# A two-layer graph network on one core: early gathers, the order of layer 0's last node pairs, and layer 1's last edge group in halves

## The diff under test

Four things. (1) Two slots instead of four are gathered in the prologue. (2) In layer 0 the sums of edges and degrees are accumulated ahead of the sum of x, and at its end the phases of the last two pairs are put in another order. (3) The half of `table` that holds x1 @ W1 is multiplied first and stored on a semaphore of its own; `b1` moves to the other half; `q_parts` is stored by the sync queue at the end, and GpSimd waits for `table` alone. (4) Layer 1's last group goes through TensorE, VectorE and ScalarE in two halves of four tiles, and `x_beta` is computed ahead of the wait for the sum.

```diff
+HALF = TILES // 2
-EARLY = 4
+EARLY = 2
 def pe_products0(pe, t):
+    hs = ps_hs[:, 0:PN]
+    pe.wait_ge(cut_edges, t + 1)
+    nc.tensor.matmul(hs, wbT, n_e[:, :], start=True, stop=False)
+    nc.tensor.matmul(hs, b_msg_row, n_deg[:, :], start=False, stop=False)
     pe.wait_ge(cut, t + 1)
-    if there(t - 1):
-        pe.wait_ge(parts, t)
-    hs = ps4[0][:, 0:PN]
-    nc.tensor.matmul(hs, waT, n_x[:, :], start=True, stop=False)
-    nc.tensor.matmul(hs, wbT, n_e[:, :], start=False, stop=False)
-    nc.tensor.matmul(hs, b_msg_row, n_deg[:, :], start=False, stop=True).then_inc(prod, 1)
+    nc.tensor.matmul(hs, waT, n_x[:, :], start=False, stop=True).then_inc(prod, 1)
 def dve_norm0(dve, t):
     if there(t - 1):
-        dve.wait_ge(tab_out, 2 * DMA * t)
+        dve.wait_ge(tab_out, DMA * t)
 def pe_pq0(pe, t):
     pe.wait_ge(x1_cp, t + 1)
     if there(t - 1):
         pe.wait_ge(p_cp, t)
+        pe.wait_ge(parts, t)
     for v in range(2):
-        x1_v, cols = x1T[:, BN * v:BN * (v + 1)], slice(v * D, (v + 1) * D)
-        nc.tensor.matmul(ps4[0][0:BN, cols], x1_v, w1_sb[:, D:2 * D], start=True, stop=True)
-        nc.tensor.matmul(ps4[3][0:BN, cols], x1_v, w1_sb[:, 0:D], start=True, stop=False)
-        last = nc.tensor.matmul(ps4[3][0:BN, cols], ones[0:1, 0:BN], b1_row, start=False, stop=True)
+        last = nc.tensor.matmul(ps4[3][0:BN, v * D:(v + 1) * D], x1T[:, BN * v:BN * (v + 1)], w1_sb[:, 0:D],
+                                start=True, stop=True)
+    last.then_inc(p_ready, 1)
+    for v in range(2):
+        cols = slice(v * D, (v + 1) * D)
+        nc.tensor.matmul(ps4[0][0:BN, cols], x1T[:, BN * v:BN * (v + 1)], w1_sb[:, D:2 * D], start=True, stop=False)
+        last = nc.tensor.matmul(ps4[0][0:BN, cols], ones[0:1, 0:BN], b1_row, start=False, stop=True)
     last.then_inc(pq, 1)
 def act_store0(act, t):
-    act.wait_ge(pq, t + 1)
+    act.wait_ge(p_ready, t + 1)
 ...
     act.dma_start(pair_rows(table, t), tab_blk[:, :, :]).then_inc(tab_out, DMA)
-    act.wait_ge(parts, t + 1)
-    act.dma_start(pair_rows(q_parts, t), q_blk[:, :, :]).then_inc(tab_out, DMA)
+def store_q0(eng, t):
+    eng.wait_ge(parts, t + 1)
+    eng.dma_start(pair_rows(q_parts, t), q_blk[:, :, :]).then_inc(q_out, DMA)
 def dve_first1(dve, t):
+    dve.wait_ge(x1_in, DMA * (t + 1))
+    nc.vector.tensor_tensor(x_beta[:, :, :], x_blk[:, :, :], beta_bc, ALU.add).then_inc(ln1, 1)
     dve.wait_ge(sum_tr, t + 1)
-    dve.wait_ge(x1_in, DMA * (t + 1))
     nc.vector.tensor_tensor(z[:, :, :], ...)
-    nc.vector.tensor_tensor(x_beta[:, :, :], x_blk[:, :, :], beta_bc, ALU.add).then_inc(ln1, 1)
-def tables_stored(eng):
-    eng.wait_ge(tab_out, PAIRS * 2 * DMA)
+def table_stored(eng):
+    eng.wait_ge(tab_out, PAIRS * DMA)
 # end of dve_layer0
-    for u in range(SLOTS):
+    for u in range(SLOTS - 1):
         step(TURNS - 1, u)
-    sums(TURNS - 1, SLOTS - 1)
+    sums(TURNS - 1, SLOTS - 2)
+    last_edge_sums()
+    dve_sum0(dve, PAIRS - 2)
+    dve_norm0(dve, PAIRS - 2)
+    last_x_sum()
+    dve_sum0(dve, PAIRS - 1)
+    dve_norm0(dve, PAIRS - 1)
     dve_parts0(dve, PAIRS - 2)
-    for phase in (dve_sum0, dve_norm0, dve_parts0):
-        phase(dve, PAIRS - 1)
+    dve_parts0(dve, PAIRS - 1)
 # end of pe_layer0
-    for u in range(SLOTS):
+    for u in range(SLOTS - 2):
         step(TURNS - 1, u)
+    edge_sums(TURNS - 1, SLOTS - 2)
+    edge_sums(TURNS - 1, SLOTS - 1).then_inc(edges_summed, 1)
+    pe_x0(pe, PAIRS - 2)
+    pe_products0(pe, PAIRS - 2)
+    x_sums(TURNS - 1, SLOTS - 2)
+    pe_mix0(pe, PAIRS - 2)
+    pe.wait_ge(acc_edges, 1)
+    x_sums(TURNS - 1, SLOTS - 1)
+    pe_turn0(pe, PAIRS - 2)
+    pe_x0(pe, PAIRS - 1, final=True)
+    pe_products0(pe, PAIRS - 1)
+    pe_mix0(pe, PAIRS - 1)
     pe_pq0(pe, PAIRS - 2)
-    pe_x0(pe, PAIRS - 1, final=True)
-    for phase in (pe_products0, pe_mix0, pe_turn0, pe_pq0):
-        phase(pe, PAIRS - 1)
+    pe_turn0(pe, PAIRS - 1)
+    pe_pq0(pe, PAIRS - 1)
 # end of act_layer0
+    act.wait_ge(acc_edges, 1)
+    act_cut_edges0(act, PAIRS - 1)
     act_x0(act, PAIRS - 1)
     act.wait_ge(acc0, G)
     act_cut0(act, PAIRS - 1)
+    act_products0(act, PAIRS - 1)
     act_store0(act, PAIRS - 2)
-    for phase in (act_products0, act_turn0, act_store0):
-        phase(act, PAIRS - 1)
+    act_turn0(act, PAIRS - 1)
+    act_store0(act, PAIRS - 1)
 # start of sp_layer1
-    tables_stored(sp)
+    store_q0(sp, PAIRS - 2)
+    store_q0(sp, PAIRS - 1)
+    table_stored(sp)
+    sp.wait_ge(q_out, PAIRS * DMA)
 # end of dve_layer1
     dve_second1(dve, PAIRS - 2)
-    dve_logits(dve, SLOTS - 1, G - 1, 2)
+    dve_logits(dve, SLOTS - 1, G - 1, 2, range(HALF))
     sums(TURNS - 1, SLOTS - 2)
-    weigh(TURNS - 1, SLOTS - 1)
+    weigh(TURNS - 1, SLOTS - 1, 0)
+    dve_logits(dve, SLOTS - 1, G - 1, 2, range(HALF, TILES))
+    weigh(TURNS - 1, SLOTS - 1, 1)
     dve_third1(dve, PAIRS - 2)
     sums(TURNS - 1, SLOTS - 1)
 # end of pe_layer1
+    for u in range(SLOTS - 1):
+        step(TURNS - 1, u)
+    pre_activation(TURNS - 1, SLOTS - 1, 0)
+    pe_turn1(pe, PAIRS - 2)
+    pre_activation(TURNS - 1, SLOTS - 1, 1)
+    summed(TURNS - 1, SLOTS - 2)
     summed(TURNS - 1, SLOTS - 1)
```

More of the change, by code:

```diff
@@ L183, in build @@
         ps_side = bank("ps_side")
+        ps_hs = bank("ps_hs")
         ld_dst, ld_par, memset_ok, iota_ok, acc_zero = (sem(n) for n in ("ld_dst", "ld_par", "memset_ok", "iota_ok", "acc_zero"))
@@ L193, in build @@
         x_tr, x_cp, cut, prod, prod_cp, mix = (sem(n) for n in ("x_tr", "x_cp", "cut", "prod", "prod_cp", "mix"))
-        x1_tr, x1_cp, pq, p_cp, parts = (sem(n) for n in ("x1_tr", "x1_cp", "pq", "p_cp", "parts"))
-        q_split, ln0, ln1, tab_out = (sem(n) for n in ("q_split", "ln0", "ln1", "tab_out"))
+        x1_tr, x1_cp, p_ready, pq, p_cp, parts = (sem(n) for n in ("x1_tr", "x1_cp", "p_ready", "pq", "p_cp", "parts"))
+        q_split, ln0, ln1, tab_out, q_out = (sem(n) for n in ("q_split", "ln0", "ln1", "tab_out", "q_out"))
+        edges_summed, acc_edges, cut_edges = sem("edges_summed"), sem("acc_edges"), sem("cut_edges")
+        gath_end = sem("gath_end")
         cleared = sem("cleared")
@@ L373, in sp_x_pair, with act_cut_edges0, act_cut0 @@
                 sp.dma_start(x_blk[:, :, :], pair_rows(x, t)).then_inc(x_in, DMA)
-        def act_cut0(act, t):
+        def act_cut_edges0(act, t):
             if there(t - 1):
                 act.wait_ge(mix, t)
-            for to, of, n in ((n_x, acc_x, D), (n_e, acc_e, D), (n_deg, acc_deg, 1)):
+            for to, of, n in ((n_e, acc_e, D), (n_deg, acc_deg, 1)):
                 last = nc.scalar.copy(to[0:n, :], of[0:n, bass.ds(PN * t, PN)])
-            last.then_inc(cut, 1)
+            last.then_inc(cut_edges, 1)
+        def act_cut0(act, t):
+            nc.scalar.copy(n_x[:, :], acc_x[:, bass.ds(PN * t, PN)]).then_inc(cut, 1)
         def pe_x0(pe, t, final=False):
@@ L401, in pe_products0 @@
         def pe_products0(pe, t):
+            hs = ps_hs[:, 0:PN]
+            pe.wait_ge(cut_edges, t + 1)
+            nc.tensor.matmul(hs, wbT, n_e[:, :], start=True, stop=False)
+            nc.tensor.matmul(hs, b_msg_row, n_deg[:, :], start=False, stop=False)
             pe.wait_ge(cut, t + 1)
-            if there(t - 1):
-                pe.wait_ge(parts, t)
-            hs = ps4[0][:, 0:PN]
-            nc.tensor.matmul(hs, waT, n_x[:, :], start=True, stop=False)
-            nc.tensor.matmul(hs, wbT, n_e[:, :], start=False, stop=False)
-            nc.tensor.matmul(hs, b_msg_row, n_deg[:, :], start=False, stop=True).then_inc(prod, 1)
+            nc.tensor.matmul(hs, waT, n_x[:, :], start=False, stop=True).then_inc(prod, 1)
         def act_products0(act, t):
             act.wait_ge(prod, t + 1)
-            nc.scalar.copy(turned[:, 0:PN], ps4[0][:, 0:PN]).then_inc(prod_cp, 1)
+            nc.scalar.copy(turned[:, 0:PN], ps_hs[:, 0:PN]).then_inc(prod_cp, 1)
         def pe_mix0(pe, t):
+            if there(t - 1):
+                pe.wait_ge(x1_cp, t)
             for v in range(2):
@@ L481, in dve_parts0 @@
             if there(t - 1):
-                dve.wait_ge(tab_out, 2 * DMA * t)
+                dve.wait_ge(q_out, DMA * t)
             nc.vector.tensor_copy(hi, q).then_inc(q_split, 1)
@@ L491, in act_store0 @@
         def act_store0(act, t):
-            act.wait_ge(pq, t + 1)
+            act.wait_ge(p_ready, t + 1)
             if there(t - 1):
-                act.wait_ge(tab_out, 2 * DMA * t)
+                act.wait_ge(tab_out, DMA * t)
             nc.scalar.copy(tab_blk[:, :, D:2 * D], ps4[3][0:BN, 0:2 * D].rearrange("p (v d) -> p v d", v=2)).then_inc(p_cp, 1)
@@ L514, in pe_turn1 @@
             if there(t - 1):
-                pe.wait_ge(ln1, LN1_STEPS * (t - 1) + 1)
+                pe.wait_ge(ln1, LN1_STEPS * (t - 1) + 2)
             for v in range(2):
@@ L562, in accumulate, with dve_logits @@
```

(76 more changed lines are left out.)

## The program it belongs to

```python
# N = 6250 nodes, E = 106250 edges sorted by dst, D = 128, all float32
# layer 0: a linear message per edge, mean over the edges of each node, linear + relu
msg = concat([x[src], edge_attr]) @ W_msg.T + b_msg
h   = segment_sum(msg, dst) / max(deg, 1)
x1  = layernorm(x + relu(concat([x, h]) @ W_app.T + b_app))
# layer 1: a sigmoid weight per edge, weighted sum over the edges of each node
w   = sigmoid(relu(concat([x1[src], x1[dst]]) @ W1 + b1) @ W2 + b2)
agg = segment_sum(w[:, None] * x1[src], dst)
out = layernorm(x1 + layernorm(x1 + agg) * gamma + beta)
```

## Where the time went without the edit

| | before |
|---|---|
| median of 3 runs | 2181.16 us (2178.41 to 2184.42) |
| the profiled execution: its time, its span | 2181.37 us, 2179.5 us |
| busy: PE / DVE / POOL | 1546.4 (71%) / 1333.6 (61%) / 1592.2 us (73%) |
| layer 0 gathers, POOL L205 | 832, 953 ns each, 792.8 us busy; idle before them 266.5 us, of it "issue" 250.8 us |
| layer 1 gathers, POOL L804 | 832, 960 ns each, 798.4 us busy; idle before them 285.4 us, of it "issue" 245.5 us |
| chain that ended last | POOL 45%, PE 21%, issue 18%, DMA 10%, DVE 2% |

### Its profile

The page is one execution under the profiler, slowest core; times in us unless marked ns, Lnnn a source line. Parts: engine busy times, 40 slices in busy tenths (PEclk is TensorE's granted clock), DMA queues, the critical chain, the costliest instruction groups (busy, mean ns, idle before and its releaser), DMA issues.

```text
span 2179.5 us, 38681 instructions
## 1 busy us (share of the span) xinstructions
PE 1546.4 (71%) x10412; PEld 1373.2 (63%) x10412; DVE 1333.6 (61%) x5925; ACT 130.0 (6%) x322; POOL 1592.2 (73%) x1672
## 2 busy tenths in 40 slices
PE   1877777877788678678756777767677677776764
PEld 1766666666667566566546666666666666665764
DVE  2855665656656665666336566676666566666666
ACT  3000000000000000000010000000000000000000
POOL 5777777777777777777377777777777777777772
PEclk9877877778867896886768888888888888888887
DMA  3444443444444444444255555555555555555551
GB/s 97 141 115 109 130 122 111 130 113 111 131 112 118 124 121 117 116 121 113 63 137 144 148 146 145 146 145 147 146 146 147 144 149 145 142 148 146 148 140 51
DMA packets 190065, 279.26 MB, mean 128 GB/s; under 512 B 78083, under 2 KB 123290, under 8 KB 190027
## 3 DMA queue, kind: packets, MB, share of 16 engines
q0 software_dynamic: 66560, 163.68, 28.0%
q1 hardware_dynamic: 103774, 100.66, 16.0%
q10 hardware_dynamic: 19693, 14.48, 2.3%
HBM read 263.98 MB, written 14.69 MB: 128 GB/s over the span
## 4 chain that ended last, share of the span: by engine, by line
POOL 45%; PE 21%; issue 18%; DMA 10%; DVE 2%; POOLq 0%; SPq 0%; ACT 0%; DVEq 0%; ACTq 0%
POOL ring L205 28%; POOL ring L804 18%; PE ps L894 8%; DMA ring<-table,src_slot 7%; PE ps L896 4%; PE ps_agg L692 4%; PE ps_agg L907 3%; DMA ring<-in_x_dram,src_slot 2%; DMA x_blk<-in_x_dram 1%; DVE S L861 0%; PE ps L471 0%; DMA src_slot<-in_src_dram 0%; PE ps L473 0%; PE ps L392 0%; PE ps L393 0%
## 5 line engine op out<-in xcount | busy, mean ns | idle before, releaser
L804 POOL DMA_INDIRECT ring<-table,src_slot x832 | 798.4, 960 | 285.4 <-issue 245.5
L205 POOL DMA_INDIRECT ring<-in_x_dram,src_slot x832 | 792.8, 953 | 266.5 <-issue 250.8
L692 PE MATMUL ps_agg<-S,ring 128*128 128x128 f32 x3328 | 528.3, 329 | 248.2 <-DMA ring<-in_x_dram,src_slot 211.9
L894 PE MATMUL ps<-ring,ident 128*128 128x128 f32 x1664 | 485.0, 383 | 292.9 <-DMA ring<-table,src_slot 274.1
L692 PEld LDWEIGHTS ps_agg<-S,ring 128*128 128x128 f32 x3328 | 496.9, 239 | 286.8 <-DMA ring<-in_x_dram,src_slot 229.2
L894 PEld LDWEIGHTS ps<-ring,ident 128*128 128x128 f32 x1664 | 346.2, 258 | 310.6 <-issue 216.7
L573 DVE SCALAR_TENSOR_TENSOR act_out<-ps,bcast 128x128 f32<-128x128 f32 x832 | 190.1, 286 | 258.7 <-PE ps L896 258.5
L896 PE MATMUL ps<-q_win,ST 128*128 128x128 bf16 x2496 | 347.9, 262 | 0.0
L896 PEld LDWEIGHTS ps<-q_win,ST 128*128 128x128 bf16 x2496 | 269.5, 122 | 28.7
L861 DVE TENSOR_SCALAR S<-iota_w,rel,weight 128x128 f32<-128x128 f32 x832 | 223.0, 362 | 6.4 <-ACT weight L579 5.0
L907 PE MATMUL ps_agg<-S,ring 128*128 128x128 f32 x1664 | 209.4, 280 | 3.5 <-DVE S L861 3.5
(11 more groups left out here) (113 smaller groups left out, 1057.0 us busy)
## 6 DMA issues: line engine op xcount, KB each, us to landing
ring<-in_edge_attr_dram SPq DMA_DIRECT2D x103, 512.0 KB, 3.5
rel_bc<-rel_rows SPq DMA_DIRECT2D x104, 256.0 KB, 3.5
ring<-in_x_dram,src_slot POOLq DMA_INDIRECT x832
ring<-table,src_slot POOLq DMA_INDIRECT x832
q_win<-q_parts SPq DMA_DIRECT2D x104, 96.0 KB, 2.2
table<-tab_blk ACTq DMA_DIRECT2D x26, 242.0 KB
q_parts<-q_blk ACTq DMA_DIRECT2D x26, 181.5 KB
src_slot<-in_src_dram SPq DMA_DIRECT2D x206, 4.0 KB
```

Of the source, the lines that this page charges most:

```text
L205: nc.gpsimd.indirect_dma_start(out=ring[:, u, j * D:(j + 1) * D], out_offset=None, in_=x, in_offset=bass.IndirectOffsetOnAxis(ap=src_slot[ ...
L692: last = nc.tensor.matmul(ps_agg[u % 2][:, at:at + W], ring[:, u, lhs_at + j * D:lhs_at + (j + 1) * D], S[:, u, j, :], start=j == 0, stop= ...
L804: nc.gpsimd.indirect_dma_start(out=ring[:, u, 2 * j * D:2 * (j + 1) * D], out_offset=None, in_=table, in_offset=bass.IndirectOffsetOnAxis( ...
L894: nc.tensor.matmul(cols, ident[:, :], ring[:, u, (2 * j + 1) * D:(2 * j + 2) * D], start=True, stop=False)
```

## On the chip

Change in run time: -0.25%.

Over 20 runs each, the changed kernel takes 2176.19 us (2170.65 to 2181.90) against 2181.39 us: ratio 0.9975, 95% interval 0.9968 to 0.9982, or 5.5 us faster. In two later sets of runs the ratio was 0.9970 (0.9958 to 0.9981) and 0.9965 (0.9953 to 0.9976). The forecast was 2170 us, 11 us faster.

What follows compares the result with a forecast made beforehand. POOL's own issue was taken to bound both layers, so only its waits could shrink: 8.5 us at the branch plus 2.6 between the layers, 0 at the end, makes 11.1 us, so about 2170 us, between 2165.5 and 2175.

Steps and rivals of the forecast that it cites:

- the branch: Before layer 0's later gathers: with two early slots POOL's wait for a free slot shrinks from 12.62 to about 4.1 us, gaining 8.5.
- between the layers: POOL's 32.26 us wait before layer 1's gathers: split product and no wait for q_parts save 3.6, new waits cost 1, leaving 2.6.
- the end: Tail after the last gather: DVE is behind; halves save TensorE time but add a second ACT round, 0 on balance.
- a price between the layers: End of layer 0: the last norm waits for the previous pair's table store, the last product for its parts; 1 us.
- the strongest way to the other side: Without four full slots POOL returns the 8.5 us as slot waits, and new waits plus second ACT round cost 3: 2184 us.
- The gathers: Both layers: gathers follow each other every 1.25 us, bound by POOL's own issue; no cost inside layer 1 was counted.

## Afterwards

### Why the prediction was right about the direction and wrong about the size

The forecast was 11.1 us faster: 8.5 at the branch, 2.6 between the layers, nothing at the end. Measured were 5.5 to 7.7 us (ratios 0.9975, 0.9970 and 0.9965). The main cause of the shortfall, by the traces, is that layer 1's gathers became 3.9 us longer; a price between the layers that was put too low comes second, with 2.1 us.

**The branch: right.** The wait of GpSimd (POOL) past the branch was to shrink from 12.62 to 4.1 us; it fell to 3.69, a gain of 8.9. With two early slots alone and nothing else changed, the kernel before took 0.9949 of its time, 11 us less: the gain stays and the lost cushion of gathered slots costs nothing, so the strongest way to the other side, which had the gain given back as waits for slots, did not happen.

**The gathers: the step that failed, and the main cause of the shortfall.** The forecast said that the change pays only where POOL waits for others, took the 1.25 us pitch of the gathers as given, and so put the cost of the change inside layer 1 at nothing. But the pitch depends on what VectorE runs beside the gathers. The change moved x_beta, an add of two tensors in SBUF (the on-chip memory), ahead of the wait for TensorE's transposes. The change counts it with layer 1's last group, but it runs in every turn of layer 1, and in its new place it follows straight on the weighted one-hots, which often end as POOL begins the second or third gather of a group. Beside x_beta some gathers take over 1.15 us instead of 0.945: 16, 10 and 10 of them in three profiled executions of the changed kernel, 7, 11 and 13 in three of other kernels with x_beta early, and none in the five executions with x_beta behind z, the sum that waits for TensorE. Layer 1's gathers, first to last, took 1055.8 us on average in those six and 1051.9 in those five: 3.9 us, of which 3.7 are the excess beside x_beta (4.1 us against 0.4). With x_beta alone put back the kernel fell to 0.9948 of the time before, and on one chip beside the changed kernel to 0.9946 against 0.9965, 4.2 us. With x_beta alone moved, the kernel before became 2 us slower (1.001, 1.000 to 1.002). So the mechanism is shown and its price is 2 to 6 us; it varies with the phase in which a run falls.

The Trainium skill's "SBUF — State Buffer", section "Who interferes with whom", has a VectorE instruction with two SBUF inputs contend with a GpSimd instruction that reads SBUF. The traces agree where x_beta follows the one-hots: x_beta reads two SBUF tensors and the gathers read their indices there, while z, which reads one of its inputs from PSUM, starts 0.08 us into a gather that takes 0.98 us. They also show what the rule by itself does not tell: behind z, x_beta can start 0.05 to 0.16 us into a gather at no cost.

**Between the layers: the saving right, its price mis-sized.** Two things were to save 3.6 us here: layer 1's half of the last product is multiplied and stored first, and GpSimd no longer waits for q_parts. They save 3.9: from the end of the last mix (TensorE's last product ahead of the last pair's layernorm) to the first gather of layer 1 it takes 15.9 us in each of three kernels without them, and 12.0 in each of three that have them with the old order of the pairs. Against that the new order of the last two pairs was put at 1 us, for two new waits; it costs 3.1 on average (POOL waits 31.4 us in five executions with it, 28.3 in three with the old order). The two waits are there, and cost 1.7 us in every execution: VectorE's norm waits 1.3 us for the table store of the pair before, and the last product 0.6 us for the parts, so that it is 13.7 us from the last mix to the first gather instead of 12.0. This is the norm's wait in the profile of the changed kernel:

```profile
1074.97 0.17 DVE L342 TENSOR_SCALAR var<-moments 121x2 f32<-121x2 f32 x1 [1.31 <-DMA table<-tab_blk]
```

The rest, 1.4 us on average, is a term that the forecast did not have: the last mix itself comes later, and only in some executions. In the new order a sum of x runs ahead of the mix of the last pair but one. The last mix ends 19.0 to 19.2 us after the last gather of layer 0 in three executions with the new order, in which TensorE's granted clock was 0.50 to 0.51 (1.2 GHz) in the last 3 us of those gathers, and 15.8 to 15.9 us after it in the two in which it was 1.00 (2.4 GHz). With the old order it ends at 14.9 to 17.5, 16.4 on average over six executions. So POOL waits 32.6 to 32.8 us in the three and 29.4 to 29.6 in the two. In the profiled execution of 2181.90 us, one of the three, the new order took all of the saving.

**The end: nothing clear of the spread.** The last group in halves was to change nothing. In the changed kernel the last group's sum comes 16.2 us after the last gather's end and the tail is 34.7 us, both on average over three executions; in the profiled execution of the kernel before they are 15.8 and 34.7. But in two other kernels without halves the sum came at 17.4 and 18.7. Over the three without halves it is 17.3 on average, over the eight with them 16.3, so the halves may have saved about 1 us; these runs do not show it.

With the sizes measured, −8.9 at the branch, −3.9 and +3.1 between the layers, +3.9 in layer 1 and nothing at the end make 5.8 us, against 5.5 to 7.7 measured. The times alone do not rank the two causes: with x_beta alone put back the kernel took 5.9 and 4.2 us less than the changed one, with the old order alone put back 7.2 and 0.9. That both put back (0.9951) were no faster than one of them alone is not explained; the intervals, 3 to 4 us wide to each side, leave room for it.

### What to carry to other kernels

Where an engine is the bottleneck by its own issue, look at what the others run beside it: an instruction moved off a wait on a non-critical engine lands in another moment of the bottleneck's work, and in a loop it lands there every turn. Ask of every moved instruction how often it runs, not only where its last instance stands. And of a new order of a short serial tail, write down which engine each step now waits for, and what it costs when TensorE runs at its lower clock: here the new waits cost 1.7 us in every execution, and the last mix, put behind a sum, came 2.7 us later where the clock was low.

### What the runs showed of the hardware

An indirect gather that takes 0.945 us alone takes 1.24 to 1.32 beside an add of two SBUF tensors of 0.41 us, when the add starts from the gather's start to 0.08 us into it; 0.18 us ahead of it the gather took 1.05, and at 0.21 to 0.6 us into it 0.94 to 0.98. One relation holds all of the held-up ones together: in the six executions with x_beta early, every gather whose add started between 0.20 us ahead of it and 0.08 us into it, 83 in all, ended 1.23 to 1.24 us after the add's start, that is 0.82 us after the add's end. So the gather acts as if one step of it, some 0.12 us after its start (0.945 less 0.82, an estimate), waited for the end of the add; an add that starts later costs next to nothing. With x_beta behind z, three gathers whose add started 0.10 to 0.19 us ahead of them were held up in the same way (1.03 to 1.13 us), but starts of 0.05 to 0.16 us into the gather cost nothing (0.94 to 0.95), so where the edge lies, and whether z ahead of it moves it, stays open.

With the new order of layer 0's last pairs the wait between the layers fell into two groups, and TensorE's clock goes with it in all five profiled executions: 32.6 to 32.8 us where the granted clock was 0.50 to 0.51 in the last 3 us of layer 0's gathers, 29.4 to 29.6 where it was 1.00. Here are the stretches of 1040 to 1047 and 1047 to 1053 us in two executions of the changed kernel, first of the slower group, then of the faster (length, busy us and instructions of PE, PEld, DVE, ACT and POOL, granted clock, DMA share, GB/s):

```profile
1040.00:1047.00 7.00, 6.55 (x43) 4.83 (x42) 0.00 (x0) 1.23 (x4) 5.17 (x7) 0.99 0.17 50
1047.00:1053.00 6.00, 6.00 (x23) 5.04 (x24) 0.36 (x2) 0.36 (x1) 3.70 (x4) 0.50 0.19 55
```

```profile
1040.00:1047.00 7.00, 6.55 (x46) 5.04 (x45) 0.58 (x3) 1.23 (x4) 5.48 (x6) 1.00 0.22 56
1047.00:1053.00 6.00, 4.41 (x30) 3.53 (x28) 2.12 (x10) 0.36 (x1) 3.95 (x5) 1.00 0.18 49
```

TensorE is busy for 6.55 of 7.00 us in both; then one goes on at 1.2 GHz and the other at 2.4. The sum of x in this stretch, 16 matmuls, takes

```profile
1048.88 3.62 PE L727 MATMUL ps_agg<-S,ring 128*128 128x128 f32 x16
```

in the one and

```profile
1048.32 1.95 PE L727 MATMUL ps_agg<-S,ring 128*128 128x128 f32 x16
```

in the other, and the mix of the last pair but one, which comes behind it, starts 1.7 us after the last gather of layer 0 has ended in the one and 1.5 us before that in the other: 3.2 us, as much as lies between the two waits (32.8 and 29.6 us). What decides at which level such a stretch runs, these runs do not show.
